# Splitting transfers of 125 partitions into 112 + 13, and six partial tables in place of nine

### What is the reference?

```python
# block 0: mean over the edges of each source node
row, col = edge_index
msg = x[col] * sigmoid(abs(curv[row] - curv[col])[:, None] * W_curv[:, 0] + b_curv)
mean = segment_sum(msg, row, N) / maximum(cnt, 1)
x = layernorm(x + gelu(mean @ W_lin.T + b_lin))
# block 1: v_e = mean of edge_attr_64 by source node, then a two-layer network
x = layernorm(x + relu(relu(concat([x, v_e, u]) @ W1 + b1) @ W2 + b2))
# block 2: five layers: concat(segment_max(h[src], dst), segment_mean(h[src], dst)) @ wl.T + h @ wr.T,
#          layer norm, silu, residual; then a small network
# block 3: aggr = segment_sum(relu(x[src] + edge_attr_10 @ W_edge + b_edge), dst, N); network; batch norm
```

### What was edited?

A helper `move` issues a transfer of NB = 125 partitions as two, of partitions 0 to 111 and 112 to 124; it replaces the single transfer at the loads of x, the loads of the tables and the stores to `xc_rows`, `h_rows` and `out`, and the waits count twice as many increments. The number of tables goes from nine to six; the table index now runs on over a pair of chunks. In `nodes01` each table has its own buffer: table 0 goes straight to the accumulator, even tables are issued by ScalarE's queue, odd ones by SyncE's behind the weights, and no load waits for an add.

```diff
@@ -37,7 +37,8 @@
 EP = P * T
 W1 = TC + 1
 K10 = 10
-NT = 9
+NT = 6
+EVEN = NB // 16 * 16
 TROWS = -(-(N + 1 + P) // P) * P
 RW = 2 * D + 1
 GR = 3
...
@@ -375,6 +376,10 @@
 
     def nodes(ap):
         return ap.rearrange("(b a) d -> b (a d)", a=NA)
+
+    def move(eng, to, source, done):
+        for at in (slice(0, EVEN), slice(EVEN, NB)):
+            eng.dma_start(to[at, :], source[at, :]).then_inc(done, 16)
 
 
     xc_rows = nc.dram_tensor("xc_rows", [N + 1, D + 1], F32).ap()
...
@@ -477,9 +482,9 @@
                     sp.sem_inc(hot_used, 2)
                     sp.dma_start(ends_i[:, 0, :], t["src_pad"]).then_inc(loaded, 16)
                     sp.dma_start(ends_i[:, 1, :], t["dst_pad"]).then_inc(loaded, 16)
-                    sp.dma_start(x0[:].rearrange("b a d -> b (a d)"), nodes(t["x"])).then_inc(x_loaded, 16)
+                    move(sp, x0[:].rearrange("b a d -> b (a d)"), nodes(t["x"]), x_loaded)
                     sp.dma_start(curv[:], t["node_vec"].rearrange("(b a) -> b a", a=NA)).then_inc(x_loaded, 16)
-                    sp.dma_start(h[:].rearrange("b a d -> b (a d)"), nodes(t["x"])).then_inc(x_loaded, 16)
+                    move(sp, h[:].rearrange("b a d -> b (a d)"), nodes(t["x"]), x_loaded)
                     sp.dma_start(src_turned[:], t["src_turned"]).then_inc(turned_loaded, 16)
                     sp.wait_ge(const_done, 2)
                     sp.dma_start(prev_last[1:P, :], t["dst_pad"][0:P - 1, T - 1:T],
...
@@ -490,7 +495,7 @@
                     sp.dma_start(h_rows[N:N + 1, :], zero[0:1, 0:D]).then_inc(zeros_stored, 16)
                     sp.dma_start(xc_rows[N:N + 1, :], zero[0:1, 0:D + 1]).then_inc(xc_stored, 16)
                     sp.wait_ge(xc_ready, 2)
-                    sp.dma_start(nodes(xc_rows[0:N, :]), xc[:].rearrange("b a d -> b (a d)")).then_inc(xc_stored, 16)
+                    move(sp, nodes(xc_rows[0:N, :]), xc[:].rearrange("b a d -> b (a d)"), xc_stored)
                     sp.wait_ge(half_ready, 2)
                     sp.dma_start(by_tile.rearrange("t p -> (t p)").rearrange("(q k) -> q k", k=T),
                                  src_half[:]).then_inc(half_put, 16)
...
@@ -918,11 +923,12 @@
                                 if i % GR == 0:
                                     pool.wait_ge(sums_held, c * NG + (i // GR + 1))
 
-                                pool.wait_ge(table_done[i % NT], c * (16 * TC // NT) + 16 * (i // NT + 1))
+                                at = k * TC + i
+                                pool.wait_ge(table_done[at % NT], g * (16 * 2 * TC // NT) + 16 * (at // NT + 1))
                                 pool.sem_inc(stepped, 1)
                                 pool.indirect_dma_start(
-                                    tables[i % NT], bass.IndirectOffsetOnAxis(ap=to_row[:, k, i:i + 1], axis=0),
-                                    sums[:, k, i, :], None, compute_op=ALU.add).then_inc(table_done[i % NT], 16)
+                                    tables[at % NT], bass.IndirectOffsetOnAxis(ap=to_row[:, k, i:i + 1], axis=0),
+                                    sums[:, k, i, :], None, compute_op=ALU.add).then_inc(table_done[at % NT], 16)
                                 if i == NT - 1:
                                     pool.sem_inc(sent[1 - k], 1)
                     for i in range(NT):
...
@@ -936,9 +942,8 @@
         tile_src = sb_top("picked_src", [P, 2, PICKED, P], F16)
         with ExitStack() as ctx:
             sb, ps = tiles(ctx, "nodes01")
-            AHEAD = 4
             acc = sb("acc", [NB, NA, RW])
-            part = sb("part", [NB, AHEAD, NA * RW])
+            part = sb("part", [NB, NT - 1, NA * RW])
             y = sb("y", [NB, NA, D])
             y2 = sb("y2", [NB, NA, D])
             scratch = sb("scratch", [NB, NA, D])
...
@@ -965,32 +970,27 @@
 
                 @block.sync
                 def _(sp):
-                    for i in range(NT):
-                        if i >= AHEAD:
-                            sp.wait_ge(tab_added, i - AHEAD + 1)
-                        sp.dma_start(part[:, i % AHEAD, :], nodes(tables[i][0:N, :])).then_inc(tab_got[i % AHEAD], 16)
-                        if i == AHEAD - 1:
-                            for n in w:
-                                sp.dma_start(w[n][:], t["w_" + n]).then_inc(wl, 16)
-                            for n in b:
-                                sp.dma_start(b[n][:], bc(t["b_" + n], [NB, D])).then_inc(wl, 16)
-                            sp.dma_start(u0[:], t["u0"]).then_inc(wl, 16)
+                    for n in w:
+                        sp.dma_start(w[n][:], t["w_" + n]).then_inc(wl, 16)
+                    for n in b:
+                        sp.dma_start(b[n][:], bc(t["b_" + n], [NB, D])).then_inc(wl, 16)
+                    sp.dma_start(u0[:], t["u0"]).then_inc(wl, 16)
+                    for i in range(1, NT, 2):
+                        move(sp, part[:, i - 1, :], nodes(tables[i][0:N, :]), tab_got[i])
                     sp.wait_ge(h_ready, 1)
-                    sp.dma_start(nodes(h_rows[0:N, :]), h[:].rearrange("b a d -> b (a d)")).then_inc(h_put, 16)
-                    sp.wait_ge(h_put, 16)
+                    move(sp, nodes(h_rows[0:N, :]), h[:].rearrange("b a d -> b (a d)"), h_put)
+                    sp.wait_ge(h_put, 32)
 
                 @block.vector
                 def _(dve):
                     v = nc.vector
                     link = Chain(dve, nchain)
                     flat = acc[:].rearrange("b a d -> b (a d)")
-                    for i in range(NT):
-                        dve.wait_ge(tab_got[i % AHEAD], 16 * (i // AHEAD + 1))
-                        if i == 0:
-                            v.tensor_copy(flat, part[:, 0, :]).then_inc(tab_added, 1)
-                        else:
-                            v.tensor_tensor(flat, flat, part[:, i % AHEAD, :], ALU.add).then_inc(tab_added, 1)
-                        dve.wait_ge(tab_added, i + 1)
+                    dve.wait_ge(tab_got[0], 32)
+                    for i in range(1, NT):
+                        dve.wait_ge(tab_got[i], 32)
+                        v.tensor_tensor(flat, flat, part[:, i - 1, :], ALU.add).then_inc(tab_added, 1)
+                        dve.wait_ge(tab_added, i)
                     link(v.tensor_scalar(out_share[:], acc[:, :, 2 * D], 1.0, None, ALU.max))
                     link(v.reciprocal(out_share[:], out_share[:]))
                     v.tensor_tensor(acc[:], acc[:], bc(out_share[:].unsqueeze(2), [NB, NA, RW]),
...
@@ -1018,6 +1018,9 @@
 
                 @block.scalar
                 def _(act):
+                    move(act, acc[:].rearrange("b a d -> b (a d)"), nodes(tables[0][0:N, :]), tab_got[0])
+                    for i in range(2, NT, 2):
+                        move(act, part[:, i - 1, :], nodes(tables[i][0:N, :]), tab_got[i])
                     lin0.act(act, nc, ps_turn, held)
                     act.wait_ge(gelu_in, 1)
                     nc.scalar.activation(y2[:], y[:], ACT.Gelu).then_inc(gelu_out, 1)
...
@@ -1219,8 +1222,8 @@
                         def _(sp):
                             source_rows.load_first(sp, t["src_pad"], by_tile, index, tile_src, L + 1)
                             sp.wait_ge(silu_out, L * 3 + 2)
-                            sp.dma_start(nodes(h_rows[0:N, :]), hl[:].rearrange("b a d -> b (a d)")).then_inc(h_put2, 16)
-                            sp.wait_ge(h_put2, L * 16 + 16)
+                            move(sp, nodes(h_rows[0:N, :]), hl[:].rearrange("b a d -> b (a d)"), h_put2)
+                            sp.wait_ge(h_put2, L * 32 + 32)
                             sp.sem_inc(stepped, 1)
 
                         @block.gpsimd
...
@@ -1630,8 +1633,8 @@
                         sp.dma_start(w2[:], t["w_last2"]).then_inc(f_loaded, 16)
                         sp.dma_start(vec[:], bc(t["last_vecs"].unsqueeze(0), [NB, 4, D])).then_inc(f_loaded, 16)
                         sp.wait_ge(f_done, 1)
-                        sp.dma_start(nodes(out), h[:].rearrange("b a d -> b (a d)")).then_inc(f_put, 16)
-                        sp.wait_ge(f_put, 16)
+                        move(sp, nodes(out), h[:].rearrange("b a d -> b (a d)"), f_put)
+                        sp.wait_ge(f_put, 32)
 
                     @block.gpsimd
                     def _(pool):
```

More of the change, by code:

```diff
@@ L61 @@
 NGT = (NA + TG - 1) // TG
-assert CENTRE <= 2048 and 2 * NA % RING == 0 and EP >= E and TC % GR == 0 and TC % NT == 0
+assert CENTRE <= 2048 and 2 * NA % RING == 0 and EP >= E and TC % GR == 0 and 2 * TC % NT == 0
 def bc(ap, shape):
@@ L520, in _ @@
                     pool.wait_ge(loaded, 32)
-                    pool.wait_ge(xc_stored, 32)
+                    pool.wait_ge(xc_stored, 48)
                     pool.indirect_dma_start(head[:], None, xc_rows,
@@ L541, in _ @@
                     link(v.memset(zero_h[:], 0.0))
-                    dve.wait_ge(x_loaded, 48)
+                    dve.wait_ge(x_loaded, 80)
```

(6 more changed lines are left out.)

### What does the profiler show before the change?

One profiled execution on the slowest core, in us unless ns is written; L12 is line 12 of the kernel. 1 busy time (PEld: TensorE's weight loads), 2 busy tenths in 40 slices (PEclk: granted clock), 3 DMA queues, 4 the chain that ended last, 5 costly groups with the idle time before them and its releaser, 6 DMA issues. The chain is left out here.

```text
span 7121.5 us, 153329 instructions
## 1 busy us (share of the span) xinstructions
PE 4797.6 (67%) x58704; PEld 4073.8 (57%) x58704; DVE 5197.7 (73%) x10265; ACT 2626.7 (37%) x1616; POOL 4907.7 (69%) x4185
## 2 busy tenths in 40 slices
PE   4212211211138999699969998899969998588985
PEld 4212211211126777577757776677757776488884
DVE  7656555555238999699969998799969997666663
ACT  0112212211014555355544555355535554133331
POOL 3588888888606777577757776677757776277773
PEclk9655555555559999799979999899979998688775
DMA  6466666666312333233323333233323333122230
GB/s 261 94 93 101 104 93 92 105 100 93 48 63 88 117 112 118 74 114 115 119 83 100 117 119 115 66 119 119 119 62 119 119 119 93 28 79 74 77 79 26
DMA packets 439539, 701.05 MB, mean 98 GB/s; under 512 B 214983, under 2 KB 320483, under 8 KB 417663
## 3 DMA queue, kind: packets, MB, share of 16 engines
q0 software_dynamic: 232128, 183.26, 16.8%
q1 hardware_dynamic: 181392, 224.52, 11.5%
q10 hardware_dynamic: 25920, 291.97, 10.3%
HBM read 302.91 MB, written 396.35 MB: 98 GB/s over the span
## 5 line engine op out<-in xcount | busy, mean ns | idle before, releaser
L231 POOL DMA_INDIRECT sage_edges_got<-h_rows,all_index x2550 | 2634.1, 1033 | 1163.5 <-issue 1148.6
L281 PE MATMUL sage_edges_ps_feat<-sage_edges_hots,all_parts 125*64 125x320 bf16 x45000 | 3122.3, 300 | 145.4 <-DVE sage_edges_hots L253 145.2
L281 PEld LDWEIGHTS sage_edges_ps_feat<-sage_edges_hots,all_parts 125*64 125x64 bf16 x45000 | 2530.7, 110 | 714.2 <-DVE sage_edges_hots L253 194.0
L253 DVE TENSOR_SCALAR sage_edges_hots<-all_picked_src,all_node_id 125x1280 bf16<-125x1280 f16 x3750 | 1882.8, 565 | 137.7 <-PE sage_edges_ps_feat L281 72.9
L923 POOL DMA_INDIRECT table<-scatter_sums,scatter_to_row x810 | 1371.3, 1693 | 311.1 <-issue 193.4
L231 POOL DMA_INDIRECT last_edges_got<-h_rows,all_index x630 | 609.0, 967 | 327.0 <-issue 327.0
L878 PE MATMUL scatter_ps_pick<-all_curv_part,scatter_turned_hot 125*128 125x25 bf16 x2430 | 70.1, 182 | 1024.9 <-DVE scatter_turned_hot L777 1024.9
L1135 ACT ACTIVATE sage_edges_both<-sage_run_max 128x1728 f32<-128x1728 f32 x150 | 498.6, 3324 | 665.4 <-DVE sage_run_max L1167 656.7
L1138 ACT ACTIVATE sage_edges_both<-sage_run_sum 128x1728 f32<-128x1728 f32 x150 | 495.5, 3303 | 494.2 <-DVE sage_run_sum L1167 494.2
L878 PEld LDWEIGHTS scatter_ps_pick<-all_curv_part,scatter_turned_hot 125*128 125x128 bf16 x2430 | 67.1, 104 | 1030.5 <-DVE scatter_turned_hot L777 1030.5
L1167 DVE TENSOR_TENSOR_SCAN sage_run_sum<-sage_edges_mask_sum,sage_edges_ps_work 128x1792 f32<-128x1792 bf16 x150 | 583.0, 3886 | 5.1
(11 more groups left out here) (312 smaller groups left out, 4922.3 us busy)
## 6 DMA issues: line engine op xcount, KB each, us to landing
scan_rows<-sage_edges_both ACTq DMA_DIRECT2D x150, 1728.0 KB
all_picked_src<-by_tile SPq DMA_DIRECT2D x180, 320.0 KB
sage_edges_got<-h_rows,all_index POOLq DMA_INDIRECT x2550
first_rows<-prep_zero SPq DMA_DIRECT2D x30, 877.5 KB
scatter_filled<-first_rows SPq DMA_DIRECT2D x30, 877.5 KB, 16.4
scatter_tile_src<-by_tile SPq DMA_DIRECT2D x30, 864.0 KB
scatter_rows<-in_edge SPq DMA_DIRECT2D x30, 864.0 KB, 9.9
sum_rows<-last_edges_both ACTq DMA_DIRECT2D x30, 864.0 KB
```

The lines of the kernel that those rows point to most:

```text
L231: pool.indirect_dma_start(got[:, k, i, :], None, rows, bass.IndirectOffsetOnAxis(ap=index[:, k, i:i + 1], axis=0)).then_inc(self.gathered[ ...
L253: nc.vector.tensor_scalar(hots[:, (k * NA + a) % RING, :], tile_src[0:NB, k, PICKED - self.xt:PICKED, :].rearrange("b t e -> b (t e)"), no ...
L281: ins = nc.tensor.matmul(ps_feat[side * D:(side + 1) * D, q, 0:SPAN], parts[:, a, s, :], hots[:, (k * NA + a) % RING, at:at + SPAN], start ...
```

### How long did it take before?

| | us |
|---|---|
| median of 3 runs (lowest to highest) | 7113.34 (7110.95 to 7125.68) |
| profiled execution, its own time | 7123.43 |
| its span | 7121.5 |
| busy: DVE (VectorE) / POOL (GpSimd) / PE (TensorE) / ACT (ScalarE) | 5197.7 / 4907.7 / 4797.6 / 2626.7 |
| POOL, 810 scatters to the tables (L923): busy / idle before | 1371.3 / 311.1 |
| last scatter issued / first table load issued / last table add starts | 1922.7 / 1930.85 / 2047.40 |
| last store (`out`) issued | 7113.36 |

### Faster or slower?

New time over old: 0.9864, so faster.

| | before | after |
|---|---|---|
| median, us (runs) | 7119.51 (4) | 7026.15 (4) |
| lowest to highest | 7110.95 to 7139.83 | 7018.92 to 7030.33 |
| ratio after / before | | 0.9864, 95% interval 0.9846 to 0.9882 |
| span of the profiled execution | 7121.5 | 7023.0 |

The account below looks back on a forecast made before the run. The prediction took the table stretch to be bound by its loads and VectorE's start in prep by the loads of x. Its terms, 88 + 34 + 5.5 - 5 = 123 us saved, gave 6990 us, range 6972 to 7018.

Parts of the forecast that it names:

- Five engines of sixteen: Table loads: DMA engines 0.31 busy at 133 GB/s, read as five engines of sixteen; each 1.61 MB load costs 12.1 us.
- Split 112 + 13 it should cost 3.8 to 4.4: Table stretch: each split load takes 3.8 to 4.4 us, not 12.1; six take some 25; 88 us saved.
- With latency and one or two adds of 3.52 behind: End of the table stretch: six loads of some 25 us plus latency and one or two adds, about 32 us.
- Prep: Start of the kernel: loads of x, spread over sixteen engines, land near 12 us, not 46.65; 34 us saved.
- everything that VectorE does behind them, up to the first-row scatter, moves with it: Prep: VectorE's work behind the loads of x starts earlier along with them, part of the 34 us saved.
- Scatters: Scatter stage: a table comes round after 11.2 us, not 16.8; only a few late landings are waited for, 5 us lost.
- The rival: Scatter stage: landings as late as 12.7 us cost 200 us over 135 rounds, about 7190 us; chance of slower 0.02.
- Stores: Last store takes about 4.5 us, saving 3.5 of the final 8; stores of the layers save 2 us for all.

### Why was the prediction right in its direction and missed the size?

**Main cause of the measured outcome.** The kernel went from 7119.5 to 7026.2 us because partial tables were loaded on sixteen DMA engines and not on five, and three fewer of them: 65.6 of the 98.5 us between the two traces. With nine tables and only their loads split the kernel took 7071.6 us against 7118.7, and this stretch 48.2 us less; with six tables and nothing split it took 7074.9, and the stretch 37.1 us less. Another 28.4 us came from prep: with the two loads of x unsplit again the first scatter fell back from 278.1 to 300.1 us and the kernel to 7040.1, where the kernel before took 7112.9 beside it.

**Five engines of sixteen: right.** The prediction read a DMA share of 0.31 as five engines. Alone on the chip, four loads of 125 partitions kept 0.32 of the engines busy at 134 GB/s. The Trainium skill, page "DMA: Bandwidth & Descriptors", section "Why a DMA increments its semaphore by 16 and not by 1", says that a transfer is spread over the largest number of engines up to 16 that divides its outer dimension; for 125 that is 5, and the trace agrees, with 0.31 to 0.32 of sixteen.

**The step that failed: the cost of one table, "Split 112 + 13 it should cost 3.8 to 4.4".** This took the rate of whole 128-partition transfers, 430 GB/s, for the new shape. A table took about 7.1 us, read from the kernel before with nothing but its nine table loads split. In a kernel that only moves blocks, each shape alone, the DMA engines are all busy in both shapes (0.97 and 1.01), but move 231 GB/s with 112 + 13 partitions and 429 with 128. It is the shape and neither the direction nor the second queue: four loads took 30.8 us on one queue and 30.1 on two, 18.1 and 18.8 over 128 partitions, and stores 27.8 against 17.4. Which part of the chip holds the rate down is not shown and stays open.
**The step that was passed over: the order on SyncE's queue.** "With latency and one or two adds of 3.52 behind" assumed that adds run beside the loads. SyncE first issues eleven small weights and biases, and two of these took 5.9 and 7.6 us to issue; table 1 was issued 19 us after table 0, and the first add needs it. VectorE then had all five adds, 17.7 us, behind 1941. From the first issue to the end of the last add it took 54.9 us where 32 were forecast. With the tables loaded over 128 partitions and the order kept it was 47.0, with the odd tables issued first and the shape kept 52.2, with both changed 33.3, and that kernel took 7002.0 us. The two limits hid each other, so neither change alone shows its size.

The trace of the kernel before showed the same delay on a small scale. A bias took 11.04 us to issue, table 4 was issued only behind the weights and biases, and its add came 17.5 us after the one before, not 12.1:

```profile
1961.61 11.04 SPq L976 DMA_DIRECT2D nodes_b_l1h<-in_b_l1h  x1
...
1981.49 21.39 SPq L971 DMA_DIRECT2D nodes_part<-table  x5
1981.64 3.52 DVE L992 TENSOR_TENSOR nodes_acc<-nodes_acc,nodes_part 125x3225 f32<-125x3225 f32 x1 [8.62 <-DMA nodes_part<-table]
...
1999.09 3.52 DVE L992 TENSOR_TENSOR nodes_acc<-nodes_acc,nodes_part 125x3225 f32<-125x3225 f32 x1 [13.93 <-DMA nodes_part<-table]
```

**Prep: mechanism right, term too large (34 forecast, 28.4 measured).** The order of issue did not change: x is issued ahead of the zeros in both kernels, at 1.8 us. What changed is the spread over the engines. x was expected near 12 us and landed at 14.25. The step "everything that VectorE does behind them, up to the first-row scatter, moves with it" then missed a wait that the earlier start laid open: `prev_last`, 127 numbers of four bytes issued behind x on the same queue, held VectorE 5.0 us, to 37.30. In the kernel before VectorE came to it at 64.72 and did not wait. Of the 32.4 us by which VectorE started earlier, 27.4 were left there. Why so small a transfer, issued at 4.36, landed so late is not shown.

**Scatters: right.** Scatters were expected to land well before their table's turn came again, with 5 us set aside for late ones; GpSimd's longest wait for a table was 1.1 us, and the stage took 1618.6 us against 1616.2. The stage of the kernel with nine tables and split loads took 1619.9, so not even the 2.4 can be put down to the number of tables. The rival, 1.5 us lost at every round of the tables, did not happen.

**Stores: right for the last one, too small to tell for the others.** From the issue of the last store to the end it took 4.8 us in place of 8.1. In the layers SyncE waits 3.5 us for the store in place of 7.4, but VectorE's work beside it ends 7.4 us after the store's issue in both kernels, so little is gained there. The 2 us forecast for all of them cannot be checked: the 3.5 us measured from the division to the last store are far below the 22 us by which the layers differ between traces.

The terms as measured give 28.4 - 2.4 + 65.6 + 3.5 + 3.4 = 98.5 us; the shortfall against the forecast is 22.4 us for the tables and 5.6 for prep, and the other three terms together came out 4 us better than forecast.

### What carries over to other kernels?

The busy share of the DMA engines told here how many took part (0.31 for five of sixteen), not how fast they were: take the price of a transfer from one of the same shape, and where no row has that shape, widen the range. Where arrays can be padded to 128 partitions, one transfer of 128 was better here than 112 + 13, which was better than 125 (18, 31 and 51 us for four blocks of 1.6 MB). Small transfers issued ahead of large ones on the same queue held these back by 19 us here, so issue what the first consumer needs first; and where two limits end close to each other, test them together as well as alone.

### What did the runs show of the hardware?

- Four loads of blocks with 12.9 KB per partition, each test alone on the DMA engines: 112 partitions 26.4 us, 112 + 13 30.8, 96 partitions 23.4, 120 + 5 36.0, 128 partitions 18.1. So 96 partitions, with 25% fewer bytes, are slower than 128.
- With rows of 6.4 KB, four loads over 112 + 13 took 15.3 us and over 128 10.4.
- Issuing one of the four biases of 31 KB on SyncE's queue took 0.3 to 0.5 us for some and 5.9 to 7.6 us for others in the kernel after, and up to 15.6 us in the kernel that issued its table loads first. That the queue was full at the long ones is a guess; no trace shows how full it was.
- The five layers, in which these kernels differ at most by the split of their stores, took 4004 to 4026 us in eight profiled executions, one of each kernel: a spread as large as what single experiments here set out to show, so such differences are to be read in the stage that was changed. The kernel before, with whole stores, took 4026, and two kernels with the same whole stores 4007 and 4020, so the split does not explain the spread.
